# A fused attention and quantised feed-forward block: loads paced behind the rows of maxima, x plus bias added early into another buffer, biases in common steps, first-layer tiles rounded two at a time

## The chip, the cores and the metric

The kernel runs on one core of one Trainium2 chip. The metric is the device time in microseconds (us) of one execution. The profiler also records one execution; its span is the time from the first to the last instruction.

## The reference

`x` has 16 blocks of 128 rows with 256 columns; `ctx` has 16 blocks of 128 rows with 64 columns (keys and values are both `ctx`). Everything is float32.

```
x = x + attention(layernorm(x), ctx, ctx) @ Wc.T + bc
        # 16 heads of 16 columns in 4 groups; a group shares 16 columns of ctx as key and value
        # probs = softmax(q k^T / 4)
x = x + ffn(layernorm(x))
        # ffn: y = fake_quant(x, s1, -8..7);  W1, W2: fake_quant with max|W| / 7, -8..7
        # b1, b2: fake_quant with s1*sw1, s2*sw2
        # h = fake_quant(relu(y @ W1.T + b1), s2, 0..15);  out = h @ W2.T + b2      (1024 hidden columns)
```

## The kernel before

Five engines run streams of their own that are written out by hand and meet at semaphores: TensorE (`pe`), VectorE (`dve`), ScalarE (`act`), GpSimd (`pool`) and SyncE (`sp`), which only issues DMAs. Nothing reorders them: each engine does its list in the order of the text. All lists are loops over periods p = 0 to 15 with some code behind them; in period p the attention of block p begins, and the rest of blocks p-1 to p-4 and the feed-forward of earlier blocks fill it.

One block b goes through these stations:

- `stats1`, or `sums1` and `squares1` on ScalarE with `mean1` and `root1` on GpSimd: mean and root of the first layernorm, two blocks at a time by the table `SUMS`. `norm1` writes Q.
- `q_turn` (TensorE, period b-1) transposes Q into the bank P_QT, `q_out` (ScalarE) copies it to QT.
- `scores(p, j)`, j = 0 and 1, is TensorE's pair of tasks on the halves of the four banks P_S: `maxima(p, j)` makes scores of block p with the queries in rows, `exponents(p, j)` makes those of block p-2 with the keys in rows, into the other half.
- `row_max(b, j)` (VectorE) takes the negated row maxima of 1024 columns, `turn_max` transposes them into NMT, and SyncE's `maxima(b)` moves them by four small DMAs (QT<-NMT, "the rows of maxima") into a spare row of QT, so that the exponents come out with their maximum subtracted. `exponents` of block b in period b+2 waits for all four.
- `exps` (ScalarE) makes PR, `attend` (TensorE, period b+3) P_AT, `divide` (VectorE; AS, RSUM, ON, ONT) normalises, `project` (TensorE) multiplies by Wc into P_PJ, `add_x` (VectorE) adds X into X1. Before, X has by then had the bias bc added in place by GpSimd (L412), one block in each period.
- `rstd2`, `norm2`, `round2` (GpSimd; VE2, RS2, NM2, RQ2, YA, YB, YR) normalise and round. `turn(n)` transposes a group of blocks (n = 0: blocks 0 to 3) into P_QT, `turned` copies to YT.
- `hidden(i)` multiplies by one eighth of W1 (tile i; eight tiles for a group), `relu(i)` (ScalarE) writes tile i into one of four buffers HF, `quantise(i)` (VectorE) rounds it into HM. `whole(k)` multiplies HM by W2 for block k, `result(k)` adds it to X1 into X, `store(k)` sends it out.

The places of these are tables: `HID[p]` lists the tiles of period p (first list between `scores(p, 0)` and `scores(p, 1)`, second behind the projection), `UNITS[p]` the blocks of `whole`, `SEARCH[p]` the pieces of the weights whose maximum `abs_max` takes, `SCALE[p]` the pieces that `w_scaled` (ScalarE) and `w_int` (GpSimd) scale and round. `max_over_rows` and `scales_of_weights` (VectorE) turn the maxima into scales in periods 4 and 5. `biases` and `correction` prepare the two biases on GpSimd; `relu(0)` waits for the first bias. All tiles `hidden(0)` to `hidden(16)` use the one bank P_H, so each waits for the relu before it. `IDLES` are matmuls of zeros. W1, W2, Wc, the scales and the biases are loaded from ScalarE's queue, everything else from SyncE's.

## Time and profile before

| | |
|---|---|
| median of 3 runs | 159.73 us (158.37 to 159.94) |
| the profiled execution | 159.38 us |
| its span | 156.8 us |
| TensorE / VectorE busy | 129.6 (83%) / 118.6 (76%) us |
| ScalarE / GpSimd busy | 89.5 (57%) / 86.1 (55%) us |
| mean granted clock of TensorE | 0.975 |
| loaded and stored by DMA | 9.14 MB |

The shares are averages over stages with different limits, so the timeline (all instructions in order of time, with the idle time of the engine before each and what ended it) says more here than the sums. Starts are in microseconds from the start of the span. Around the span, 2.6 us of the execution lie outside it.

### The profile page before, as it was taken

To read this page: it belongs to the slowest core of one execution; us is meant where nothing else is said; L and a number is where in the kernel's file an instruction comes from. 1 tells how busy PE (TensorE), PEld (TensorE's weight loads), DVE (VectorE), ACT (ScalarE), POOL (GpSimd) and SP (SyncE) were. 2 spreads that over 40 slices of the span, in tenths; PEclk is the share of its full clock that TensorE was granted. 3 is DMA by queue.
4 is the path that set the end of the run, shared out by engine and by line. 5 is a ranking of instruction groups with operands and counts; after the bars stand their busy time and mean duration, and the time that the engine had idled before them with its cause. 6 is when DMAs were issued, how large, how long until landed. Compare 5 with 4: busy or idle time off the path is not lost.

```text
span 156.8 us, 3525 instructions
## 1 busy us (share of the span) xinstructions
PE 129.6 (83%) x1188; PEld 80.6 (51%) x1188; DVE 118.6 (76%) x250; ACT 89.5 (57%) x151; POOL 86.1 (55%) x210
## 2 busy tenths in 40 slices
PE   7995498977868893797889789998877999889992
PEld 2573173735545572444355747575632435458760
DVE  4589119999799996679797877989997467965752
ACT  3135148638396871968565336666654856357770
POOL 3454505185828988898984888627264433652000
PEclk9999569999999999999999999999999999999998
DMA  4999960000000000000000010101010000102211
GB/s 112 263 360 411 361 209 2 0 6 7 2 0 6 2 1 2 1 6 1 6 0 2 0 44 0 40 1 35 1 41 2 2 33 0 38 33 69 100 67 67
DMA packets 7927, 9.14 MB, mean 58 GB/s; under 512 B 3171, under 2 KB 5862, under 8 KB 7910
## 3 DMA queue, kind: packets, MB, share of 16 engines
q1 hardware_dynamic: 5600, 6.56, 12.8%
q10 hardware_dynamic: 2310, 2.37, 4.4%
q8 instruction: 9, 0.15, 0.4%
q14 instruction: 8, 0.07, 0.1%
HBM read 6.69 MB, written 2.10 MB: 56 GB/s over the span
## 4 chain that ended last, share of the span: by engine, by line
PE 48%; DVE 20%; ACT 9%; POOL 8%; issue 7%; DMA 3%; SPq 1%; DVEq 0%; POOLq 0%; ACTq 0%
DVE NMAX L481 8%; PE P_S L743 8%; PE P_PJ L802 6%; PE P_S L738 6%; PE P_H L830 6%; PE P_AT L840 4%; PE P_S L840 4%; ACT HF L645 4%; DMA QT<-NMT 3%; PE P_AT L789 3%; PE P_PJ L874 3%; DVE AMX L451 2%; PE P_QT L733 2%; PE P_QT L830 2%; DVE HM L522 2%
## 5 line engine op out<-in xcount | busy, mean ns | idle before, releaser
L481 DVE TENSOR_REDUCE NMAX<-P_S 128x8 f32<-128x1024 f32 x32 | 38.4, 1206 | 10.9 <-PE P_S L738 10.7
L610 ACT ACTIVATE PR<-P_S 128x1024 f32<-128x1024 f32 x32 | 32.7, 1022 | 24.2 <-PE P_S L743 24.2
L743 PE MATMUL P_S<-QT,KT 32*128 32x512 f32 x128 | 38.0, 668 | 7.9 <-DVE NMAX L481 3.9
L738 PE MATMUL P_S<-KT,QT 32*128 32x128 f32 x512 | 36.8, 287 | 0.5 <-ACT QT L615 0.5
L738 PEld LDWEIGHTS P_S<-KT,QT 32*128 32x128 f32 x512 | 31.3, 190 | 2.0 <-ACT QT L615 2.0
L645 ACT ACTIVATE HF<-P_H,B,SC 128x512 f32<-128x512 f32 (+1 forms) x28 | 20.0, 716 | 18.6 <-PE P_H L830 18.4
L522 DVE TENSOR_SCALAR HM<-HF 128x512 f32<-128x512 f32 (+1 forms) x40 | 16.5, 418 | 9.8 <-ACT HF L645 9.3
L743 PEld LDWEIGHTS P_S<-QT,KT 32*128 32x128 f32 x128 | 10.3, 191 | 21.6 <-issue 17.2
L802 PE MATMUL P_PJ<-WCT,ONT 128*128 128x256 f32 x64 | 17.3, 392 | 3.5 <-DVE ONT L514 3.4
L830 PE MATMUL P_H<-YT,W1T 128*128 128x512 bf16 (+1 forms) x56 | 15.0, 350 | 5.5 <-ACT HF L645 4.4
L789 PE MATMUL P_AT<-PR,V 128*32 128x512 f32 x128 | 17.1, 604 | 1.6 <-DVE X L526 1.5
L358 POOL TENSOR_SCALAR VE<-MV 128x1 f32<-128x1 f32 x16 | 3.3, 205 | 20.3 <-DVE MV L499 19.6
L615 ACT COPY QT<-P_QT 128x512 f32<-128x512 f32 x16 | 9.3, 583 | 9.0 <-PE P_QT L733 8.9
L802 PEld LDWEIGHTS P_PJ<-WCT,ONT 128*128 128x128 f32 x64 | 10.9, 190 | 6.2 <-DVE ONT L514 5.1
L504 DVE STREAM_TRANSPOSE AS<-P_AT 128x512 f32<-128x512 f32 x16 | 11.3, 708 | 1.8 <-PE P_AT L789 1.7
L830 PEld LDWEIGHTS P_H<-YT,W1T 128*128 128x128 bf16 x56 | 4.4, 97 | 15.2 <-issue 11.8
L412 POOL TENSOR_TENSOR X<-X,BC 128x256 f32<-128x256 f32 x16 | 11.9, 745 | 0.0
L376 POOL TENSOR_SCALAR YA<-X,NM,RQ 128x256 f32<-128x256 f32 x16 | 9.6, 601 | 1.7
L733 PE MATMUL P_QT<-IDF,Q 128*128 128x128 f32 x64 | 10.4, 286 | 0.2 <-ACT YT L636 0.2
L360 POOL TENSOR_TENSOR RS<-VE,HALF 128x1 f32<-128x1 f32 x16 | 9.8, 609 | 1.3
L306 POOL TENSOR_SCALAR VE<-SSQ 128x2 f32<-128x2 f32 x6 | 1.1, 191 | 14.8 <-ACT JUNK L629 14.6
L508 DVE TENSOR_TENSOR ON<-AS,RSUM 128x256 f32<-128x256 f32 x16 | 8.7, 547 | 0.6
(110 smaller groups left out, 212.7 us busy)
## 6 DMA issues: line engine op xcount, KB each, us to landing
out_x<-X SPq DMA_DIRECT2D x16, 128.0 KB, 1.8
X<-in_x SPq DMA_DIRECT2D x3, 512.0 KB, 6.9
W1R<-in_w1t ACTq DMA_DIRECT2D x2, 512.0 KB, 7.9
W2R<-in_w2t ACTq DMA_DIRECT2D x2, 512.0 KB, 7.7
QT<-NMT SPq DMA_DIRECT2D x64, 2.0 KB
...
```

What stands on the lines that cost most here:

```text
L412: pool.tensor_tensor(X[:, p - 1, :], X[:, p - 1, :], BC[:, :], ALU.add).then_inc(xb_done, 1)
L481: vec.tensor_reduce(NMAX[:, b % 2, 2 * HG * j:2 * HG * (j + 1)].rearrange("p (g h) -> p g h", h=HG), P_S[:, 2 * j:2 * j + 2, :].rearrange( ...
L522: vec.tensor_scalar(HM[:, place, f, at], HF[:, i % 4, 0:size(n) * S], UMAX, HMAGIC, ALU.min, ALU.add).then_inc(hm_done, 1)
L610: sc.activation(PR[:, b % 2, 2 * j:2 * j + 2, :], P_S[:, 2 * j:2 * j + 2, :], ACT.Exp).then_inc(pr_done, 1)
L645: sc.activation(HF[:, i % 4, 0:size(i // NF) * S], h_bank(i), ACT.Relu, bias=B12[:, f:f + 1], scale=SC[:, CH:CH + 1]).then_inc(relu_done, 1)
L733: last = tr(P_QT[:, hh * S:(hh + 1) * S], Q[:, b % RING, hh, :, :].rearrange("p g d -> p (g d)"), IDF[:, :])
L738: return mm(P_S[:, g, hh * S:(hh + 1) * S], QT[rows, b % RING, hh, :], KT[rows, b, :], start=True, stop=True, tile_position=(32 * g, 0))
L743: return mm(P_S[:, g, :], KT[rows, b, :], QT[rows, b % RING, :, :].rearrange("p h s -> p (h s)"), start=True, stop=True, tile_position=(32 ...
L789: last = mm(P_AT[32 * g:32 * (g + 1), :], V1[:, b, g, :], PR[:, b % 2, g, :], start=True, stop=True, tile_position=(0, 32 * g))
L802: last = mm(P_PJ[:, D:2 * D], ONT[:, b % 2, j, :], WCT[:, j, :], start=(j == 0), stop=(j == DH - 1))
L830: last = mm(h_bank(i), W1T[:, j, f * 128:(f + 1) * 128], YT[:, place, j, at], start=(j == 0), stop=(j == DH - 1))
L840: mm(o_bank(k), low_half(HM[:, place, f, a:a + S]), W2T[:, f, :], start=(f == 0), stop=False)
```

## The change

- SyncE issues seven loads at the start instead of ten. The bias bc, the other parts of x, the keys and the values follow behind the rows of maxima of blocks 0 to 5. ScalarE issues the two halves of W2 in periods 1 and 2 instead of period 0, the biases in period 3 instead of 1. Of the rows of maxima of block 0, two are issued by SyncE and two by ScalarE.
- GpSimd adds bc into X1 instead of X, four blocks in each of periods 1 to 4, and none later. `add_x` reads X1.
- `biases` does the eight columns of b1 and the 256 of b2 in common steps: 9 in all instead of 13, one of them split in two, in periods 6 and 7 instead of 6 to 9; `relu(0)` waits for all nine. `rstd2` loses an operation, `correction` one of six.
- `squares1` has its own table. Sums and squares of the last blocks come in periods 7, 9 and 10. `SEARCH` is 3, 3, 2 pieces instead of 2, 3, 3, `SCALE` 3, 3, 2 pieces in periods 5 to 7 instead of 2, 2, 1, 1, 2 in periods 5 to 9.
- Tiles 1, 3, 6 and 14 go to P_AT or P_QT (`ASIDE`), so that they don't wait for the relu before them. `HID` has them earlier. The next user of the bank waits for their relu.
- VectorE rounds two tiles with one instruction; `result` stands ahead of `add_x`, `max_over_rows` ahead of the second `row_max` of period 4. The column sums and `total` are in period 9 instead of 10. In period 2 the exponents stand ahead of the maxima, as in the others.

```diff
-        HID.update({8: ([], [0, 1]), 9: ([2], [3, 4]), 10: ([5], [6, 7]), 12: ([], [8]),
-                    13: ([9], [10]), 14: ([11], [12]), 15: ([13], [14, 15])})
+        HID.update({8: ([], [0, 1]), 9: ([2, 3], [4]), 10: ([5, 6], [7]), 12: ([], [8]),
+                    13: ([9], [10]), 14: ([11], [12]), 15: ([13, 14], [15])})
+        ASIDE = {1: P_AT, 3: P_QT, 6: P_QT, 14: P_QT}
...
+        BIAS = {6: range(0, 4), 7: range(4, 9)}
+        ADDS = {1: range(0, 4), 2: range(4, 8), 3: range(8, 12), 4: range(12, 16)}
+        SUMS = {0: (4, 6), 1: (6, 8), 2: (8, 10), 3: (10, 12), 4: (12, 14), 9: (14, 16)}
+        SQUARES = {1: (4, 6), 2: (6, 8), 3: (8, 10), 4: (10, 12), 7: (12, 14), 10: (14, 16)}
...
-                if there(p - 1):
-                    pool.wait_ge(q_done, p)
-                    pool.tensor_tensor(X[:, p - 1, :], X[:, p - 1, :], BC[:, :], ALU.add).then_inc(xb_done, 1)
+                for b in ADDS.get(p, ()):
+                    if b == 0:
+                        pool.wait_ge(bc_in, 16)
...
+                    pool.tensor_tensor(X1[:, b, :], X[:, b, :], BC[:, :], ALU.add).then_inc(xb_done, 1)
...
-                vec.tensor_tensor(X1[:, b, :], P_PJ[:, D:2 * D], X[:, b, :], ALU.add).then_inc(x1_done, 1)
+                vec.tensor_tensor(X1[:, b, :], P_PJ[:, D:2 * D], X1[:, b, :], ALU.add).then_inc(x1_done, 1)
...
-                vec.tensor_scalar(HM[:, place, f, at], HF[:, i % 4, 0:size(n) * S], UMAX, HMAGIC, ALU.min, ALU.add).then_inc(hm_done, 1)
+                vec.tensor_scalar(HM[:, place, f:f + n, at], HF[:, i % 4:i % 4 + n, 0:size(k) * S], UMAX, HMAGIC,
+                                  ALU.min, ALU.add).then_inc(hm_done, n)
...
+            FIRST_PAIR = {9: 0, 11: 6}
+            LAST_PAIR = {9: 2, 10: 4, 13: 8, 14: 10, 15: 12}
...
-                    act.wait_ge(bias_steps, 7)
+                    act.wait_ge(bias_steps, 9)
...
+            def first_maxima():
+
+                act.wait_ge(nmt_done, 1)
+                for q in range(2, 4):
+                    act.dma_start(QT[HD::32, 0, :, 32 * q:32 * q + 32], NMT[32 * q:32 * q + G * HG, 0, :]).then_inc(nm_row[0], 16)
```

The order moves at three places of which the prediction speaks. The first is SyncE's list up to the rows of maxima of block 1; V1 and KT are values and keys. Before:

```order
L231 DMA X<-in_x 128x1024
L255 DMA BC<-in_bc 128x256
L239 DMA V1<-in_v1 128x512
L231 DMA X<-in_x 128x1024
L235 DMA KT<-in_kt 128x512
L266 DMA QT<-NMT 4x4x32 x4
L231 DMA X<-in_x 128x1024
L235 DMA KT<-in_kt 128x1024
L239 DMA V1<-in_v1 128x512
L266 DMA QT<-NMT 4x4x32 x4
```

And now:

```order
L239 DMA X<-in_x 128x1024
L247 DMA V1<-in_v1 128x512
L278 DMA QT<-NMT 4x4x32 x2
L252 DMA BC<-in_bc 128x256
L239 DMA X<-in_x 128x1024
L278 DMA QT<-NMT 4x4x32 x4
L243 DMA KT<-in_kt 128x512
L239 DMA X<-in_x 128x1024
L278 DMA QT<-NMT 4x4x32 x4
```

The bias, 1024 columns of x and 512 of the keys have moved behind the first rows of maxima, the last loads behind the second ones.

The second place is GpSimd from the rounding of block 2 (period 6) to that of block 3 (period 7), which TensorE's `turn(0)` waits for. Before, where RS1 and VE1 are `root1`, Q is `norm1` and the B12 and TB rows are `biases`:

```order
L385 TENSOR_SCALAR YR<-YB 128x256
L412 TENSOR_TENSOR X<-X,BC 128x256
L371 TENSOR_SCALAR W1T<-W1R 128x2x256 x2
L325 TENSOR_TENSOR B12<-B12,SC 128x8
L327 TENSOR_SCALAR TB<-B12 128x8
L329 TENSOR_TENSOR B12<-B12,TB 128x8
L331 TENSOR_SCALAR TB<-TB 128x8
L333 TENSOR_TENSOR B12<-B12,TB 128x8
L335 TENSOR_SCALAR B12<-B12 128x8
L337 TENSOR_TENSOR B12<-B12,SC 128x8
L306 TENSOR_SCALAR VE1<-SSQ1 128x2
L308 TENSOR_TENSOR RS1<-VE1,HALF 128x2
```

And now, up to the same norm of block 9 and the statistics of block 3:

```order
L398 TENSOR_SCALAR YR<-YB 128x256
L384 TENSOR_SCALAR W1T<-W1R 128x2x256
L384 TENSOR_SCALAR W2T<-W2R 128x512 x2
L337 TENSOR_TENSOR B12<-B12,SC 128x8
L339 TENSOR_TENSOR B12<-B12,SC 128x256
L341 TENSOR_SCALAR TB<-B12 128x264
L343 TENSOR_TENSOR B12<-B12,TB 128x264
L327 TENSOR_SCALAR Q<-X,NM1,RS1 128x16x16
L375 TENSOR_SCALAR VE2<-MV2,SC 128x1
L376 TENSOR_SCALAR NM2<-MV2 128x1
L378 TENSOR_TENSOR RQ2<-VE2,HALF 128x1
```

The add and the root are gone from here; the seven small steps of a bias have become four, three of them wide, and one more piece of the weights is rounded.

The third place is TensorE from the end of period 8 to the middle of period 9, with the waits. Before:

```order
L830 MATMUL P_H<-YT,W1T 128x512 [waits scales,wq_done,yts_done]
L830 MATMUL P_H<-YT,W1T 128x512
L830 MATMUL P_H<-YT,W1T 128x512 [waits relu_done,yts_done]
L830 MATMUL P_H<-YT,W1T 128x512
L743 MATMUL P_S<-QT,KT 128x512 [waits red_done,nm_row3]
L743 MATMUL P_S<-QT,KT 128x512
L738 MATMUL P_S<-KT,QT 128x128 [waits pr_done,qts_done]
L738 MATMUL P_S<-KT,QT 128x128 x7
L789 MATMUL P_AT<-PR,V 32x512 [waits as_done,pr_done]
L789 MATMUL P_AT<-PR,V 32x512 x3
```

And now:

```order
L855 MATMUL P_H<-YT,W1T 128x512 [waits scales,wq_done,yts_done]
L855 MATMUL P_H<-YT,W1T 128x512
L855 MATMUL P_AT<-YT,W1T 128x512 [waits as_done,yts_done]
L855 MATMUL P_AT<-YT,W1T 128x512
L764 MATMUL P_S<-QT,KT 128x512 [waits red_done,nm_row3]
L764 MATMUL P_S<-QT,KT 128x512
L759 MATMUL P_S<-KT,QT 128x128 [waits pr_done,qts_done]
L759 MATMUL P_S<-KT,QT 128x128 x7
L808 MATMUL P_AT<-PR,V 32x512 [waits relu_done,as_done,pr_done]
L808 MATMUL P_AT<-PR,V 32x512 x3
```

Tile 1 has lost its wait for the relu, and the attention of period 9 has gained it.

## Rows read from the trace of the kernel before

**Rows 1.** The page: busy time, share of the span and instructions of each engine.
```profile
PE 129.6 (83%) x1188; PEld 80.6 (51%) x1188; DVE 118.6 (76%) x250; ACT 89.5 (57%) x151; POOL 86.1 (55%) x210
```

**Rows 2.** Timeline, periods 0 to 2: start, us, engine, line, operation, idle before <-releaser.
```profile
10.54 2.40 SPq L266 DMA_DIRECT2D QT<-NMT  x4
...
13.75 1.28 DVE L451 TENSOR_REDUCE AMX<-W1R 128x1 f32<-128x512 f32 x2 [0.26 <-DMA W1R<-in_w1t]
...
14.95 1.22 DVE L481 TENSOR_REDUCE NMAX<-P_S 128x8 f32<-128x1024 f32 x1
...
17.70 2.08 PE L743 MATMUL P_S<-QT,KT 32*128 32x512 f32 x4 [3.80 <-DMA QT<-NMT]
...
22.99 1.23 DVE L481 TENSOR_REDUCE NMAX<-P_S 128x8 f32<-128x1024 f32 x1 [6.83 <-PE P_S L738]
```

**Rows 3.** The chain that ended last, at the same place: start, us, what.
```profile
12.42 5.24 DMA QT<-NMT
```

**Rows 4.** The page: a small load, KB and us from issue to landing.
```profile
KT<-in_kt SPq DMA_DIRECT2D x1, 64.0 KB, 2.0
```

**Rows 5.** Windows of 2 us: window, length, busy time of each engine, PEclk, DMA share, GB/s.
```profile
16.00:18.00 2.00, 0.30 (x2) 0.30 (x4) 0.16 (x1) 0.16 (x2) 1.83 (x4) 0.50 1.01 344
...
20.00:22.00 2.00, 2.00 (x15) 1.33 (x15) 0.00 (x0) 0.85 (x1) 0.00 (x0) 0.50 1.00 313
```

**Rows 6.** Timeline, VectorE: the first row maximum of blocks 3, 6, 8, 9, 11, 12.
```profile
26.13 1.22 DVE L481 TENSOR_REDUCE NMAX<-P_S 128x8 f32<-128x1024 f32 x1
...
47.09 1.23 DVE L481 TENSOR_REDUCE NMAX<-P_S 128x8 f32<-128x1024 f32 x1 [0.24 <-PE P_S L738]
...
58.43 1.23 DVE L481 TENSOR_REDUCE NMAX<-P_S 128x8 f32<-128x1024 f32 x1 [0.21 <-PE P_S L738]
...
68.68 1.21 DVE L481 TENSOR_REDUCE NMAX<-P_S 128x8 f32<-128x1024 f32 x1
...
85.38 1.23 DVE L481 TENSOR_REDUCE NMAX<-P_S 128x8 f32<-128x1024 f32 x1
...
92.21 1.22 DVE L481 TENSOR_REDUCE NMAX<-P_S 128x8 f32<-128x1024 f32 x1
```

**Rows 7.** Timeline, period 4: TensorE waits for the maximum of the weights.
```profile
38.46 0.33 PE L918 MATMUL P_H<-IDF,MXB 128*128 128x128 f32 x1 [0.66 <-DVE MXB L458]
```

**Rows 8.** Timeline, periods 6 to 8: block 3's statistics, its GpSimd work, the turn.
```profile
52.35 0.18 DVE L499 BATCH_NORM_AGGREGATE MV<-ST 128x2 f32<-128x6 f32 x1
...
58.63 0.19 POOL L358 TENSOR_SCALAR VE<-MV 128x1 f32<-128x1 f32 x1
...
61.83 0.62 PE L816 MATMUL P_QT<-IDB,YR 128*128 128x128 bf16 x8 [2.44 <-POOL YR L385]
```

**Rows 9.** Timeline, TensorE: tiles 1, 4 and 15, which wait for a relu.
```profile
66.63 0.59 PE L830 MATMUL P_H<-YT,W1T 128*128 128x512 bf16 x2 [0.96 <-ACT HF L645]
...
74.92 0.59 PE L830 MATMUL P_H<-YT,W1T 128*128 128x512 bf16 x2 [1.56 <-ACT HF L645]
...
119.72 0.59 PE L830 MATMUL P_H<-YT,W1T 128*128 128x512 bf16 x2 [0.96 <-ACT HF L645]
```

**Rows 10.** Groups by line: GpSimd's additions of bc and its roots; busy us, mean ns.
```profile
L412 POOL TENSOR_TENSOR X<-X,BC 128x256 f32<-128x256 f32 x16 | 11.9, 745 | 0.0
...
L308 POOL TENSOR_TENSOR RS<-VE,HALF 128x2 f32<-128x2 f32 x6 | 4.2, 703 | 0.5
```

**Rows 11.** The line of VectorE's ON: duration in ns, min/median/max.
```profile
L508 DVE TENSOR_TENSOR ON<-AS,RSUM x16: 424/426/989, 28.3 to 135.7; 128x256 f32<-128x256 f32 x16
```

**Rows 12.** Timeline, periods 14 to 16: attention, an ON beside an addition, projection, scores.
```profile
106.31 1.06 PE L789 MATMUL P_AT<-PR,V 128*32 128x512 f32 x8 [0.46 <-DVE X L526]
...
108.56 0.72 POOL L412 TENSOR_TENSOR X<-X,BC 128x256 f32<-128x256 f32 x1
108.58 0.99 DVE L508 TENSOR_TENSOR ON<-AS,RSUM 128x256 f32<-128x256 f32 x1
...
117.20 1.13 PE L802 MATMUL P_PJ<-WCT,ONT 128*128 128x256 f32 x4 [1.08 <-DVE ONT L514]
...
120.24 1.13 PE L743 MATMUL P_S<-QT,KT 32*128 32x512 f32 x4
```

More of the change, by code:

```diff
@@ L191, in h_bank @@
         def h_bank(i):
-            t = P_H if i <= 2 * NF or i % 2 == 0 else P_QT
+            if i <= 2 * NF:
+                t = ASIDE.get(i, P_H)
+            else:
+                t = P_H if i % 2 == 0 else P_QT
             return t[:, 0:size(i // NF) * S]
         def h_before(i):
-            return i - 1 if i <= 2 * NF else i - 2 if i > 2 * NF + 1 else -1
+            if i > 2 * NF + 1:
+                return i - 2
+            return max((j for j in range(i) if j not in ASIDE), default=-1) if i not in ASIDE and i != 2 * NF + 1 else -1
         def turn_bank(n):
@@ L264, in maxima @@
                 sp.wait_ge(nmt_done, b + 1)
-                for q in range(4):
+                for q in range(2 if b == 0 else 4):
                     sp.dma_start(QT[HD::32, r, :, 32 * q:32 * q + 32], NMT[32 * q:32 * q + G * HG, b % 2, :]).then_inc(nm_row[r], 16)
@@ L538, in _ @@
             stats1(2, 4)
[L539 removed]
+            FIRST_PAIR = {9: 0, 11: 6}
+            LAST_PAIR = {9: 2, 10: 4, 13: 8, 14: 10, 15: 12}
             for p in range(NB):
[L541 to L542 removed]
+                if p in FIRST_PAIR:
+                    quantise(FIRST_PAIR[p])
                 row_max(p, 0)
@@ L547, in _ @@
                     divide(p - 3)
+                if p == 4:
+                    max_over_rows()
                 row_max(p, 1)
                 turn_max(p)
-                if p == 4:
-                    max_over_rows()
+                for k in UNITS[p]:
+                    result(k)
                 if there(p - 3):
@@ L554, in _ @@
                     aggr2(p - 3)
-                for i in HID[p][0]:
-                    quantise(i)
-                for k in UNITS[p]:
-                    result(k)
+                if p in LAST_PAIR:
+                    quantise(LAST_PAIR[p])
                 for w, c in SEARCH.get(p, ()):
@@ L574, in _ @@
             aggr2(13)
-            quantise(17)
+            quantise(16)
             divide(14)
+            result(5)
             quantise(18)
-            result(5)
-            quantise(19)
             add_x(14)
             aggr2(14)
+            divide(15)
             quantise(20)
-            divide(15)
-            quantise(21)
             result(6)
@@ L746, in scores @@
             def scores(p, j):
-                if (p, j) == (2, 0):
-                    maxima(p, j)
-                    exponents(p, j)
-                else:
-                    exponents(p, j)
-                    maxima(p, j)
+                exponents(p, j)
+                maxima(p, j)
             def exponents(p, j):
@@ L818, in turn, with hidden @@
                 last.then_inc(turn_done, 1)
-            def hidden(i):
+            def hidden(i, period=NB):
                 n, f = divmod(i, NF)
@@ L898, in _ @@
                 for i in HID[p][0]:
-                    hidden(i)
+                    hidden(i, p)
                 idle(p, 0)
@@ L912, in _ @@
                 for i in HID[p][1]:
-                    hidden(i)
+                    hidden(i, p)
                 idle(p, 1)
```

138 lines of the change are left out of this document (71 added, 67 removed).

## The prediction

> **What bounds the kernel now.** The busy times come first: TensorE is busy for 83% of the span and VectorE for 76% [rows 1], so neither is full, and what counts is where each waits for the other. The chain of waits shows one transfer of 5.24 us near the start [rows 3]. The timeline of that place shows TensorE standing 3.80 us until the rows of maxima of block 0 land, and VectorE 6.83 us [rows 2]. The windows show the granted clock at 0.50, the lower of its two levels, from 16 to 22 us, behind the time in which TensorE had stood [rows 5]. From period 3 on I read the timeline by the first row maximum of each block [rows 6]: a plain period is a loop of `scores(p, 0)`, row maximum, `scores(p, 1)`, transposes and projection, 5.7 us long (47.09 to 58.43 is two of them). It is longer where something else comes last: GpSimd's rounding at the turn, 2.44 us in period 8 [rows 8]; the relu before each tile, 0.96 to 1.56 us [rows 9]; a result that VectorE does late, 0.46 us, and a projection that waits 1.08 us for VectorE's ONT in period 15 [rows 12]. So the bound moves: DMA, then VectorE, GpSimd, ScalarE, VectorE.
>
> I walk the new lists with the old durations from mark to mark. Marks are the starts of first row maxima.
>
> **To block 3.** Before, the last of the four rows is issued by 12.94 (10.54 and 2.40) and lands at 17.66 [rows 2, 3], behind the loads that stand ahead of it. With 0.9 MB of them gone from SyncE's queue and the 1 MB of W2 gone from ScalarE's, little is left ahead. Two rows go out on SyncE by 11.8; ScalarE has two sums first and issues its two by about 11.9. A small load takes 2.0 us to land [rows 4]: 13.9. This is the one transfer that I price by another one; from below it is 1.2 us sooner (two issues less in a row), from above it gains nothing but the four issues' overlap and lands at 17. VectorE is then the later one anyway: from 13.6 three searches at 0.64 each (half of 1.28, [rows 2]) end at 15.6, row maximum to 16.8, `scores(2, 1)` of 1.1 to 17.9, row maximum to 19.3, transposition and three more searches to 21.5. Block 3 begins at 21.5 instead of 26.13: **4.6 us**. It includes the clock: the exponents took 2.08 us there where they take 1.13 at full clock [rows 2, 12], and a stand of 1 us twice instead of 3.80 once should leave it up. If the rows land at 15, this term loses 1; if the clock falls all the same, it loses about 2.5 (2.08 against 1.13 in each of three tasks).
>
> **To block 6.** One search less in period 3 (0.64) against one more small operation (0.2): 0.4. In period 4 TensorE's wait of 0.66 for the maximum over rows [rows 7] goes, but VectorE does that work sooner on its own path: 0.3. An ON that meets an addition is gone in period 5: 0.3. Together **1.0**, block 6 at 41.5.
>
> **Block 8 and the turn.** Periods 6 and 7 have nothing that changes: block 8 at 52.8. The statistics of block 3 were there at 52.53, and GpSimd began on them only at 58.63 [rows 8]: it is 6 us behind. In periods 5 to 7 it now loses three additions at 0.72 to 0.745 (2.2, [rows 10, 12]), two roots (0.70 each, and as estimates 0.3 for each one's other step, [rows 10]: 2.0) and one small operation in each of three `rstd2`; the four additions of period 4 (2.9 instead of 0.7) and a wait for the squares of blocks 8 and 9 push the other way, and the bias steps of period 6, fewer but wide, cost about as much as before. Walked through, block 3 is rounded at 53.7, and TensorE is ready for the turn at 53.8. So the **2.44** goes, with a margin of 0.1 only; each microsecond that GpSimd is later comes back in full. What is late next is `relu(0)`: it waits for the ninth bias step, which I find at 57.6, behind two pieces of weights and five steps, and the tile is ready at 57.7.
>
> **To blocks 9 and 11.** Tile 1 no longer waits 0.96, but the relu of both must end before the pair is rounded, ahead of block 9's row maximum: 57.75, two relus, the pair, so 60.0 or **0.6** more than the turn gives. A pair is one instruction on twice the columns; I price it at 0.15 less than two, between 0 (twice the work) and 0.25 (a fixed part less). Behind it TensorE needs 7.2 us to block 10, with the column sums, and VectorE 7.4 to block 11, with two pairs in a row: 14.6 against 16.70 (68.68 to 85.38), **2.1**. The waits of 1.56 and 0.96 go, ScalarE's three relus between exponentials come in their place.
>
> **To the scores of period 16.** Block 12: no wait for the correction and the result ahead of `add_x`, 6.3 instead of 6.83, **0.5**. Then 92.21 to 120.24 is 28.0. Attention's waits of 0.46 go (three of about this size), but there VectorE's own list fills 7.1 us, so half of it only comes through, plus 0.15 for each pair. ON took 0.99 in periods 14 and 15 where an addition ran beside it and 0.42 else [rows 11, 12]: 0.57 twice. In period 15 tile 14 runs ahead and tile 15's wait of 0.96 goes, as does the 1.08 in front of the projection: that period takes 6.0 instead of 8.5. Sum 25.2, **2.8**.
>
> **The tail** stays as it is: `divide(15)` ahead of a rounding gives 0.2, the pair 32 and 33 delays `part(32)` by 0.3. Rounding two tiles at once there is hidden behind TensorE otherwise.
>
> **What costs.** The additions now lie in periods 1 to 4, where VectorE is the bound. ON beside one took 0.99 instead of 0.42, and an addition of 0.72 took 0.57 of it [rows 11, 12]. Between none and 2.3 (four ON at 0.57) I take 0.5, since each of them meets a pause between two additions as often as one, and 0.5 for pairs of tiles that meet a GpSimd operation: **-1.0**. The Trainium skill ("SBUF — State Buffer", SBUF: two separate sides) says that a VectorE operation with two SBUF inputs and a GpSimd one never share the port pair: whoever comes second is blocked until the other has ended. By that rule the four additions in a row could hold each ON of periods 3 and 4 in full, which is the upper end of 2.3; the trace agrees with the blocking (0.99 is 0.57 of waiting and 0.42 of work).
>
> The sum is 4.6 + 1.0 + 2.4 + 0.6 + 2.1 + 0.5 + 2.8 - 1.0 = 13.0. The profiled execution took 159.38 us (span 156.8, 2.6 around it), 0.35 below the median of 159.73; it becomes 146.4. I say 146.5.
>
> **Rivals.**
> - GpSimd stays the bound at the turn. For it: a margin of 0.1, the additions and a wait for ScalarE's squares in period 4. Against: some 5 us of work less in periods 5 to 7. With the turn, and then the ninth bias step in front of `relu(0)`, 2 to 3 us late: 149.5. Chance 0.2.
> - The start doesn't heal: rows of maxima land at 16 or later, or the clock falls to half as it did before [rows 5]. 3.5 to 4 of the 4.6 stay away: 150.5. Chance 0.12.
> - Periods 9 to 15 don't shrink, because VectorE's list, which is hardly shorter, is the loop there: the 2.1 and 2.8 stay away, 151.4. Chance 0.08.
> - Slower. The additions and the waits leave TensorE thin in periods 2 to 8, and the clock stays at the lower level, as it did for 6 us after one stand. At half clock the four large tasks of a plain period (1.13, 1.06, 1.13, 1.13, [rows 12]) cost 4.4 us more each period. The 13 us are gone after three such periods; from the fourth it is slower than before, 161 with four to 170 with six. Against it: periods 3 to 8 had such pauses before as well, and the two windows at half clock [rows 5] lie behind the one long stand only. Chance 0.04.
> - The change does what it says but moves nothing beyond the start, because another wait takes each place: 155. Chance 0.03.
>
> **How the numbers follow.** The forecast of 144.5 to 148.5 has 0.53. The rivals at 149.5, 150.5 and 151.4 have 0.40 between them. The range goes from 143.5 (no cost at the port, pairs at 0.25 less) to 151.5, which leaves out some 0.15. A difference under 1% can't be told here; faster by more has 0.94 (everything up to 158.1), within it 0.02, slower by more 0.04.
>
> **What the changed profile would show.** TensorE's first wait on QT<-NMT under 1 us and no slice of its clock at half; block 3's first row maximum at about 21.5, block 6's at 41.5, block 8's at 52.8, block 9's at 60, block 11's at 74.6, with 0.5 to 1 more each for the port; no wait of the turn on YR; ON at 0.42 from period 5 on; the last scores near 107. The prediction is wrong if VectorE's searches wait for W2, which is now loaded in periods 1 and 2 just ahead of its use, or if ScalarE's issues of DMAs (some 0.5 us each) make exponentials late.

## The result, and the profile after

| | before | after |
|---|---|---|
| median of 4 runs | 159.35 us (158.37 to 159.94) | 147.39 us (145.74 to 147.86) |
| the profiled execution, its span | 159.38, 156.8 us | 147.86, 144.9 us |

The ratio is 0.9238, with a 95% interval of 0.9171 to 0.9306: faster by 7.6%, where 146.5 was forecast. The profiled execution is the slowest of its four. The one whose mean granted clock was 1.0 took 145.74 (span 143.9), the three with 0.961 to 0.988 took 146.98 to 147.86 (spans 144.0 to 145.9).

First the page: busy time of TensorE and VectorE, and TensorE's granted clock in 40 slices.

```profile
PE 128.0 (88%) x1180; PEld 81.7 (56%) x1188; DVE 113.7 (78%) x233; ACT 89.3 (62%) x151; POOL 84.9 (59%) x189
...
PEclk9999556999999999999999999999999999999998
```

TensorE works almost as long as before [rows 1] in a span that is 11.9 shorter. But two slices of its clock stand at 5 and one at 6. The marks that answer to [rows 6] and to the last row of [rows 12] are, in the timeline, the first row maxima of blocks 3, 6, 8, 9, 11 and 12, and the scores of period 16:

```profile
24.46 1.23 DVE L493 TENSOR_REDUCE NMAX<-P_S 128x8 f32<-128x1024 f32 x1 [0.82 <-PE P_S L759]
...
44.59 1.23 DVE L493 TENSOR_REDUCE NMAX<-P_S 128x8 f32<-128x1024 f32 x1 [0.24 <-PE P_S L759]
...
56.13 1.23 DVE L493 TENSOR_REDUCE NMAX<-P_S 128x8 f32<-128x1024 f32 x1 [0.24 <-PE P_S L759]
...
63.29 1.21 DVE L493 TENSOR_REDUCE NMAX<-P_S 128x8 f32<-128x1024 f32 x1
...
77.23 1.22 DVE L493 TENSOR_REDUCE NMAX<-P_S 128x8 f32<-128x1024 f32 x1
...
83.43 1.22 DVE L493 TENSOR_REDUCE NMAX<-P_S 128x8 f32<-128x1024 f32 x1
...
107.97 1.13 PE L764 MATMUL P_S<-QT,KT 32*128 32x512 f32 x4
```

Each stage is the difference of two marks; before minus after is its gain. The last column gives the prediction's steps, its 1.0 for the port apart.

| stage | before | after | gain | predicted |
|---|---|---|---|---|
| start to block 3 | 26.13 | 24.46 | 1.67 | 4.6 |
| block 3 to 6 | 20.96 | 20.13 | 0.83 | 1.0 |
| block 6 to 8 | 11.34 | 11.54 | -0.20 | 0 |
| block 8 to 9 | 10.25 | 7.16 | 3.09 | 3.04 |
| block 9 to 11 | 16.70 | 13.94 | 2.76 | 2.1 |
| block 11 to 12 | 6.83 | 6.20 | 0.63 | 0.5 |
| block 12 to scores of period 16 | 28.03 | 24.54 | 3.49 | 2.8 |
| from there to the span's end | 36.56 | 36.93 | -0.37 | -0.1 |
| sum | | | 11.90 | 13.9 - 1.0 |

So one stage is 2.9 short. The others together give 10.2, where 9.3 and, with the port, 8.3 was forecast. The start reads as follows. In the chain of waits the two rows of maxima that ScalarE issues are the last:

```profile
10.28 1.40 ACTq L675
...
11.72 2.73 DMA QT<-NMT
```

In the timeline of TensorE, the multiplications of zeros ahead of the wait, the first exponents and maxima behind it, and the next two tasks of the kind:

```profile
11.64 0.81 PE L899 MATMUL P_H<-IDLE 128*128 128x512 bf16 x3
...
14.49 1.22 PE L764 MATMUL P_S<-QT,KT 32*128 32x512 f32 x2 [2.04 <-DMA QT<-NMT]
...
18.15 1.22 PE L764 MATMUL P_S<-QT,KT 32*128 32x512 f32 x2 [0.51 <-DVE NMAX L493]
...
22.18 1.22 PE L764 MATMUL P_S<-QT,KT 32*128 32x512 f32 x2
```

And the windows of the start, whose columns are stretch, length, busy time (instructions) by engine, granted clock, DMA share and GB/s:

```profile
12.00:14.00 2.00, 0.46 (x3) 0.00 (x0) 1.97 (x4) 0.68 (x2) 0.00 (x0) 1.00 0.39 75
14.00:16.00 2.00, 1.51 (x16) 1.51 (x18) 0.95 (x2) 1.72 (x8) 0.20 (x1) 0.53 0.75 197
16.00:18.00 2.00, 1.64 (x12) 0.51 (x6) 1.22 (x1) 1.02 (x1) 2.00 (x4) 0.50 0.69 237
...
22.00:24.00 2.00, 2.00 (x21) 1.80 (x20) 1.64 (x3) 1.80 (x9) 1.19 (x3) 0.50 0.60 164
24.00:30.00 6.00, 5.75 (x63) 3.43 (x59) 5.33 (x10) 4.03 (x10) 4.40 (x8) 0.97 0.30 78
```

The stand of 3.80 before [rows 2] is one of 2.04 now, and the rows land 3.2 sooner, at 14.45 instead of 17.66. But the clock is at its lower level for ten microseconds instead of some seven (16 to 23, of which [rows 5] shows two windows), and it covers all three tasks of scores on the way to block 3: pairs of instructions that take 0.70 elsewhere take 1.22.

At the turn, GpSimd's last rounding of block 3 and TensorE's transposes; then the ninth bias step, the first relu, the first pair of tiles:

```profile
56.73 0.41 POOL L398 TENSOR_SCALAR YR<-YB 128x256 f32<-128x256 f32 x1
...
57.19 0.62 PE L835 MATMUL P_QT<-IDB,YR 128*128 128x128 bf16 x8
...
60.62 0.20 POOL L353 TENSOR_TENSOR B<-B,SC 128x8 f32<-128x8 f32 x1
...
61.08 0.78 ACT L655 ACTIVATE HF<-P_H,B,SC 128x512 f32<-128x512 f32 x1 [0.66 <-PE P_H L855]
...
62.63 0.74 DVE L535 TENSOR_SCALAR HM<-HF 128x1024 f32<-128x1024 f32 x1 [0.87 <-ACT HF L655]
```

The wait of 2.44 [rows 8] is gone; YR is ready at 57.14, about when TensorE comes to it. TensorE's longest sums of waits are now these (microseconds, times, longest):

```profile
PE P_S L764 <- DVE NMAX L493: 4.3, 7, 1.1
PE P_PJ L821 <- DVE ONT L526: 2.4, 6, 0.9
PE P_S L764 <- DMA QT<-NMT: 2.0, 1, 2.0
```

No tile waits for a relu and no attention for X any more, as they did in [rows 9] and [rows 12]. Last, the line of ON, which answers to [rows 11], three ONs with what GpSimd does beside them, and the groups of the additions and of the rounding of tiles (40 single ones took 16.5 us before):

```profile
L520 DVE TENSOR_TENSOR ON<-AS,RSUM x16: 424/442/673, 26.6 to 123.3; 128x256 f32<-128x256 f32 x16
```

```profile
26.20 1.60 POOL L427 TENSOR_TENSOR X<-X,BC 128x256 f32<-128x256 f32 x2
...
26.63 0.58 DVE L520 TENSOR_TENSOR ON<-AS,RSUM 128x256 f32<-128x256 f32 x1
...
33.30 0.55 POOL L389 TENSOR_SCALAR YA<-X,NM,RQ 128x256 f32<-128x256 f32 x1
33.45 0.67 DVE L520 TENSOR_TENSOR ON<-AS,RSUM 128x256 f32<-128x256 f32 x1
...
52.38 0.41 POOL L341 TENSOR_SCALAR TB<-B 128x264 f32<-128x264 f32 x1
52.41 0.66 DVE L520 TENSOR_TENSOR ON<-AS,RSUM 128x256 f32<-128x256 f32 x1
```

```profile
L535 DVE TENSOR_SCALAR HM<-HF 128x1024 f32<-128x1024 f32 (+2 forms) x22 | 11.8, 545 | 8.3 <-ACT HF L655 5.3
...
L427 POOL TENSOR_TENSOR X<-X,BC 128x256 f32<-128x256 f32 x16 | 11.3, 737 | 4.7 <-DMA BC<-in_bc 4.7
```

### The profile page after: what moved, and what is told of

Read it like the earlier page. It is cut to its first block, busy times and chain, and to the rows that moved or that the text cites. A ratio compares the mean times of both kernels' runs of the same rounds, so it can differ in the third digit from the quotient of the medians.

```text
span 144.9 us, 3476 instructions
## 1 busy us (share of the span) xinstructions
PE 128.0 (88%) x1180; PEld 81.7 (56%) x1188; DVE 113.7 (78%) x233; ACT 89.3 (62%) x151; POOL 84.9 (59%) x189
## 4 chain that ended last, share of the span: by engine, by line
PE 50%; DVE 26%; issue 8%; POOL 5%; ACT 5%; DMA 3%; ACTq 1%; DVEq 0%; POOLq 0%
DVE NMAX L493 11%; PE P_S L759 9%; PE P_S L764 8%; PE P_PJ L821 7%; PE P_H L855 5%; PE P_AT L865 5%; PE P_AT L808 4%; PE P_S L865 4%; DVE AS L516 3%; DVE ON L520 3%; PE P_QT L754 2%; PE P_QT L855 2%; ACT YT L646 2%; DMA QT<-NMT 2%; DVE ONT L526 2%
## 5 line engine op out<-in xcount | busy, mean ns | idle before, releaser
L620 ACT ACTIVATE PR<-P_S 128x1024 f32<-128x1024 f32 x32 | 32.8, 1024 | 21.4 <-PE P_S L764 21.2
L764 PE MATMUL P_S<-QT,KT 32*128 32x512 f32 x128 | 38.9, 683 | 6.6 <-DVE NMAX L493 4.3
L759 PE MATMUL P_S<-KT,QT 32*128 32x128 f32 x512 | 38.8, 297 | 0.5 <-ACT QT L625 0.5
L759 PEld LDWEIGHTS P_S<-KT,QT 32*128 32x128 f32 x512 | 33.0, 199 | 1.5 <-ACT QT L625 1.5
L655 ACT ACTIVATE HF<-P_H,B,SC 128x512 f32<-128x512 f32 (+1 forms) x24 | 16.9, 706 | 13.4 <-PE P_H L855 13.2
L375 POOL TENSOR_SCALAR VE<-MV,SC 128x1 f32<-128x1 f32 x16 | 5.8, 364 | 22.9 <-DVE MV L511 22.1
L535 DVE TENSOR_SCALAR HM<-HF 128x1024 f32<-128x1024 f32 (+2 forms) x22 | 11.8, 545 | 8.3 <-ACT HF L655 5.3
L855 PE MATMUL P_H<-YT,W1T 128*128 128x512 bf16 (+1 forms) x40 | 10.9, 338 | 1.6 <-ACT YT L646 0.8
L655 ACT ACTIVATE HF<-P_QT,B,SC 128x256 f32<-128x256 f32 (+1 forms) x15 | 9.9, 659 | 2.4 <-PE P_QT L855 2.4
L378 POOL TENSOR_TENSOR RQ<-VE,HALF 128x1 f32<-128x1 f32 x16 | 9.3, 579 | 0.0
L865 PE MATMUL P_AT<-W2T,HM 128*128 128x256 bf16 x56 | 8.5, 274 | 0.7 <-DVE HM L535 0.6
```

What stands on the lines that cost most here:

```text
L535: vec.tensor_scalar(HM[:, place, f:f + n, at], HF[:, i % 4:i % 4 + n, 0:size(k) * S], UMAX, HMAGIC, ALU.min, ALU.add).then_inc(hm_done, n)
L620: sc.activation(PR[:, b % 2, 2 * j:2 * j + 2, :], P_S[:, 2 * j:2 * j + 2, :], ACT.Exp).then_inc(pr_done, 1)
L655: sc.activation(HF[:, i % 4, 0:size(i // NF) * S], h_bank(i), ACT.Relu, bias=B12[:, f:f + 1], scale=SC[:, CH:CH + 1]).then_inc(relu_done, 1)
L759: return mm(P_S[:, g, hh * S:(hh + 1) * S], QT[rows, b % RING, hh, :], KT[rows, b, :], start=True, stop=True, tile_position=(32 * g, 0))
L764: return mm(P_S[:, g, :], KT[rows, b, :], QT[rows, b % RING, :, :].rearrange("p h s -> p (h s)"), start=True, stop=True, tile_position=(32 ...
L855: last = mm(h_bank(i), W1T[:, j, f * 128:(f + 1) * 128], YT[:, place, j, at], start=(j == 0), stop=(j == DH - 1))
```

## The experiments

The start varies: the first row maximum of block 0 begins at 7.65 to 8.25 from profile to profile, and the clock stays down for longer or shorter. So beside the time the table has the span behind block 3's first row maximum, which leaves the start out. Times compare through the ratio to the kernel before on the same chip. "Low clock" is read from windows of 2 us.

| kernel | median us | ratio (95%) | block 3 | rest of the span | low clock |
|---|---|---|---|---|---|
| before | 159.35 | 1 | 26.13 | 130.7 | 16 to 23 |
| changed | 147.39 | 0.9238 (0.9171, 0.9306) | 24.46 | 120.4 | 14 to 24 |
| zeros_stand | 144.26 | 0.9026 (0.8958, 0.9094) | 22.41 | 120.2 | none |
| zeros_wide | 144.09 | 0.9024 (0.8957, 0.9090) | 22.06 | 120.3 | none |
| before_zeros | 157.01 | 0.9805 (0.9736, 0.9874) | 24.32 | 130.4 | none |
| rows_one_queue | 147.04 | 0.9212 (0.9142, 0.9281) | 23.60 | 120.4 | 15 to 22 |
| loads_early | 147.44 | 0.9216 (0.9138, 0.9295) | 25.27 | 120.6 | 16 to 23 |
| adds_late | 147.10 | 0.9173 (0.9104, 0.9241) | 22.84 | 121.5 | 15 to 18 |
| sums_old | 150.04 | 0.9384 (0.9316, 0.9452) | 23.92 | 124.8 | 17 to 23, 61 to 64 |
| one_bank | 150.18 | 0.9323 (0.9239, 0.9408) | 23.48 | 124.4 | 16 to 22 |
| result_late | 147.91 | 0.924, of the medians alone | 23.28 | 121.7 | 15 to 22 |
| singles | 146.37 | 0.9112 (0.9041, 0.9182) | 24.00 | 120.0 | 17 to 23 |
| zeros_some_singles | 143.57 | 0.8990 (0.8944, 0.9037) | 22.07 | 119.7 | none |
| zeros_searches | 143.12 | 0.8963 (0.8919, 0.9007) | 21.16 | 119.8 | none |

### Is it the clock that the start lost?

```diff
-        IDLES = {0: (0, 2), 1: (0, 3), 2: (2, 2), 3: (2, 1), 4: (2, 0)}
+        IDLES = {0: (0, 2), 1: (0, 12), 2: (2, 2), 3: (2, 1), 4: (2, 0)}
```

> The changed kernel with nine more multiplications of zeros at the end of period 1 (12 instead of 3, about 0.22 us each), which fill the 2.04 us in which TensorE stands for the rows of maxima of block 0. The rows land no sooner. Theory (the first term missed 2.9 us because the granted clock fell to its lower level from 14 to 24 us): the clock stays at its upper level, each of the three score tasks behind the stand takes 1.1 to 1.2 instead of 2.1 to 2.3, and the first row maximum of block 3 starts at 21.5 to 22.3 instead of 24.46; the time falls by 2 to 3, to about 145. Rival (VectorE's searches or the landing of the rows hold period 2 and 3, and the clock costs nothing there): block 3 at 24 or later, and 147.4. Second rival (the clock falls in the two pauses behind as well, with or without the stand): block 3 at 23 to 24, 146.5.

TensorE's first exponents behind the zeros, and two windows:

```profile
15.24 0.70 PE L764 MATMUL P_S<-QT,KT 32*128 32x512 f32 x2 [0.34 <-DMA QT<-NMT]
```

```profile
14.00:16.00 2.00, 1.66 (x20) 0.96 (x19) 1.50 (x3) 2.00 (x8) 0.00 (x0) 1.00 0.42 52
16.00:18.00 2.00, 1.10 (x16) 0.52 (x10) 1.22 (x1) 1.22 (x3) 1.36 (x3) 1.00 0.94 340
```

The rows landed 0.8 later than in the changed kernel here (0.5 of it because the whole program began later), and block 3 still came 2.05 sooner, at 22.41, with the clock at its upper level throughout: pairs take 0.70 again. All of it reached the end, as the rest of the span is the same. The theory holds; both rivals fall. The share of the clock in the missing 2.96 (24.46 against 21.5) is thus at least 2.05, and 2.4 by the next kernel, in which the rows were there by 14.36, as in the changed one.

The time fell by 3.1, the profiled span only by 2.3. The rest lies outside the span: 1.8 to 1.9 us in every execution with the zeros, 1.8 to 3.1 without them; no trace shows why. Nor is the clock all that differs between executions: the changed kernel's one with the clock at 1.0 had a span of 143.9, still a microsecond more than any here (141.9 to 142.8). What its start looked like stays open, as no trace of it was kept.

```diff
-        IDLES = {0: (0, 2), 1: (0, 3), 2: (2, 2), 3: (2, 1), 4: (2, 0)}
+        IDLES = {0: (0, 2), 1: (0, 12), 2: (5, 4), 3: (4, 3), 4: (2, 0)}
```

> As the kernel with nine more multiplications of zeros in period 1, and further ones in the pauses of periods 2 and 3 (5 and 4 instead of 2 and 2, 4 and 3 instead of 2 and 1). If the pauses of 0.5 to 1 us behind the stand also bring the clock down, this one keeps it up where the other doesn't, and is 1 to 2 us faster than it. If the clock is up already, the further zeros stand in front of the next task for up to 0.4 us in a period: the same or 0.5 slower.

Block 3 at 22.06, the time the same within 0.2: the short pauses behind the stand didn't need filling, and filling them cost nothing. What held block 3 here is another wait. From the timeline of VectorE, the searches of period 2 in W2:

```profile
20.86 1.28 DVE L463 TENSOR_REDUCE AMX<-W2R 128x1 f32<-128x512 f32 x2 [0.44 <-DMA W2R<-in_w2t]
22.06 1.21 DVE L493 TENSOR_REDUCE NMAX<-P_S 128x8 f32<-128x1024 f32 x1
```

Without these 0.44, block 3 would have begun at about 21.6 (an estimate). That is the sign "VectorE's searches wait for W2" that the prediction named; in the changed kernel the slower start hid it. So the clock's fall alone, with W2 there in time, is some 2.8 by estimate (24.46 less 21.6).

Did the same cost lie in the kernel before? The same edit there, with 20 multiplications of zeros in period 1.

> The kernel before, with 20 instead of 3 multiplications of zeros in period 1, which fill the 3.80 us in which TensorE stands for the rows of maxima of block 0; nothing else of the change. Theory (the clock's fall behind that stand was a cost of its own there too): the granted clock stays at its upper level, the rows land at 17 to 18 as before, and the score tasks of about 2.1 behind it take 1.1: two of them lay on the path, so block 3 begins at 24 to 24.7 instead of 26.13 and the time falls by 1.5 to 2.2, to about 158. Rival (the transfer hid it): block 3 at 26, no change.

Block 3 at 24.32 instead of 26.13, 157.01. The clock's fall was a cost of 1.8 us before as well (the ratio's interval ends at 0.9874, so the gain is there, but whether it is 2% isn't settled), and the prediction's 4.6 counted it as healed.

### What did the loads give?

In the first kernel SyncE issues all four rows of block 0:

```diff
-                for q in range(2 if b == 0 else 4):
+                for q in range(4):
...
-                    first_maxima()
```

> The changed kernel with all four rows of maxima of block 0 issued by SyncE (ScalarE issues none). In the changed kernel two issues on ScalarE took 2.02 us while SyncE issued its own two in 1.26, so the two queues hardly overlapped. Theory (the split gains little): the last row lands at 14.4 to 15.0 instead of 14.45, TensorE stands 2.0 to 2.6 us, and the time is within 0.5 of the changed kernel. Rival (the split is what brought the rows forward): they land at 15.7 or later, 1.2 us more, 148.6.

The exponents began at 14.80 instead of 14.49, the time is the same. Two issues on ScalarE took 2.02 us beside SyncE's two in 1.26, four on SyncE alone take 2.2 to 2.4. The Trainium skill ("DMA: Bandwidth & Descriptors", Issuing engines are not separate DMA queues) says that issuing from several engines saves only the sequencer's time for the issues; here even that was 0.3 us.

In the second the loads stand where they were:

```diff
                 if p == 0:
-                    sp.dma_start(BC[:, :], bc.rearrange("(a n) -> a n", a=1).to_broadcast([S, D])).then_inc(bc_in, 16)
-                    load_x(4)
+                    load_x(5)
+                    load_k(3)
+                    load_v(1)
...
                 if p == 0:
                     first_maxima()
+                    load_w2(0)
+                    load_w2(1)
```

> The changed kernel with the loads as before the change: BC, the fifth part of X and the third of KT ahead of the rows of maxima on SyncE, both halves of W2 in period 0 on ScalarE; the split of the rows stays. Theory (the pacing is worth what the start gained, 1.67 us, as rows land 3.2 us sooner and the lower clock was there before too): the rows land at 17 to 17.7, block 3 starts at 26 to 27.5, the time is 149 to 150. Rival (GpSimd's additions wait in period 1 for BC and later for parts of X, and early loads help them, so that later stages gain): 148 or less. If the additions held up the start in this kernel, it is above 150.

The exponents began at 15.86, so the rows landed just before, not at 17: 1.4 later than with the pacing, 0.4 of it because the program began later. Block 3 came 0.8 later than in the changed kernel, whose clock stayed down for ten microseconds; it came 1.7 to 2.0 later than in the paced kernels whose clock stayed down for seven as here (23.28 to 23.60 in rows_one_queue, one_bank and result_late). So by the marks the pacing is worth some 1.3 to 1.6 at a like clock (an estimate). The time is 147.44, the same: the expectation of 149 to 150 was wrong, and as this kernel's ratio and the changed one's overlap almost wholly, the times can't tell what the pacing gives. Of the 3.2 by which the rows land sooner than before, some 1.8 are not the pacing's; by which other edit they come no run tells apart.

### What freed the turn?

```diff
-        ADDS = {1: range(0, 4), 2: range(4, 8), 3: range(8, 12), 4: range(12, 16)}
+        ADDS = {p: range(p - 1, p) for p in range(1, NB + 1)}
```

> The changed kernel with the additions of the bias where they were: one in each period from 1 on (that of block p-1 in period p), still from X into X1. Theory (GpSimd's being ahead at the turn rests on the early additions): periods 5 to 7 each do one more of 0.74 us, so the rounding of block 3 comes up to 2.2 us later and TensorE waits for YR in period 8 by 1.2 to 2.2, as the margin of the changed kernel is 0; ON meets an addition again in periods 14 and 15, 0.57 each if it lies on the path. Periods 3 and 4 gain 0 to 0.5. Time 148.5 to 150. Rival (the early additions cost as much at the port as they give): 147.4 or less.

The turn came as soon behind block 8's mark (54.42) as in the changed kernel, 1.08 against 1.06, so the theory falls. What was late instead is the ninth bias step, ahead of the first relu, and then attention:

```profile
55.50 0.62 PE L835 MATMUL P_QT<-IDB,YR 128*128 128x128 bf16 x8
...
60.08 0.78 ACT L655 ACTIVATE HF<-P_H,B,SC 128x512 f32<-128x512 f32 x1 [1.35 <-POOL B L353]
...
61.67 1.07 PE L808 MATMUL P_AT<-PR,V 128*32 128x512 f32 x8 [0.80 <-ACT HF L655]
```

Period 8 is 0.66 longer, periods 9 to 15 are 0.5 longer, and periods 3 to 5 only 0.09 shorter (20.04 against 20.13). That 0.09 is what the additions cost at the port. So the early additions are worth 1.0 in the profile behind block 3. In the time it doesn't show (147.10): block 3 came 1.6 sooner here, with the clock down for three microseconds instead of ten.

The additions don't matter at the turn because GpSimd waits in periods 5 and 6 anyway, for the weights that ScalarE scales: 0.55 and 0.99 in the changed kernel, 0.18 and 0.70 here. Before the change it waited longest (this row of before isn't among those shown above):

```profile
46.66 1.32 POOL L371 TENSOR_SCALAR W1T<-W1R 128x512 bf16<-128x512 f32 x2 [2.92 <-ACT W1R L652]
```

ScalarE had 1.79 us of squares and sums ahead of these weights. The next kernel puts them back:

```diff
-        SUMS = {0: (4, 6), 1: (6, 8), 2: (8, 10), 3: (10, 12), 4: (12, 14), 9: (14, 16)}
-        SQUARES = {1: (4, 6), 2: (6, 8), 3: (8, 10), 4: (10, 12), 7: (12, 14), 10: (14, 16)}
+        SUMS = {p: (2 * p + 4, 2 * p + 6) for p in range(6)}
+        SQUARES = {p + 1: SUMS[p] for p in SUMS}
```

> The changed kernel with ScalarE's sums and squares, and so GpSimd's roots, in the periods in which they were before (two blocks of sums in each of periods 0 to 5, their squares one period later). Additions, biases and scales stay as changed. Theory: the run with late additions showed that the additions don't set when block 3 is rounded (YR came 1.03 us behind block 8's first row maximum with them and 1.01 without), because GpSimd waits for ScalarE's scaled weights in period 6; what freed the turn is that ScalarE no longer does 1.79 us of sums and squares ahead of the first weights in period 5, and that GpSimd has two roots less. So here TensorE waits for YR in period 8 by 1.5 to 2.5 us, block 9 comes as much later, and the time is 149 to 150. Rival (the biases' common steps or the weights' new periods freed it): no wait on YR over 0.5 us, 147.4 to 148.

GpSimd's first piece of weights, and the turn:

```profile
44.09 2.03 POOL L384 TENSOR_SCALAR W1T<-W1R 128x512 bf16<-128x512 f32 x3 [2.35 <-ACT W1R L662]
...
59.63 0.62 PE L835 MATMUL P_QT<-IDB,YR 128*128 128x128 bf16 x8 [1.96 <-POOL YR L398]
```

The wait on YR is back with 1.96, and block 8 to 9 takes 10.41, as long as before the change. The windows show why more than the wait came back:

```profile
58.00:60.00 2.00, 0.37 (x7) 0.37 (x8) 1.69 (x4) 0.00 (x0) 1.82 (x4) 1.00 0.01 1
60.00:62.00 2.00, 2.00 (x27) 1.67 (x25) 0.28 (x1) 1.55 (x2) 1.83 (x5) 0.74 0.04 8
62.00:64.00 2.00, 2.00 (x8) 1.60 (x7) 1.16 (x2) 1.17 (x2) 1.62 (x5) 0.50 0.00 0
```

Behind this stand the clock fell too, and the second half of period 8 took 5.41 instead of 3.95. With ScalarE's fuller periods 6 and 7, blocks 6 to 8 took 12.67, another 1.1. The profiled execution is the longest of its four (151.66; 149.45 to 150.33 the others), so the clock's share may be absent from the others. The tables of sums and squares, not that of the additions, free the turn. The biases' common steps and the weights' new periods are in this kernel too, so they alone don't; whether the turn needs them as well no run tells.

### Banks, results, pairs

All tiles of the first two groups in one bank:

```diff
-        ASIDE = {1: P_AT, 3: P_QT, 6: P_QT, 14: P_QT}
+        ASIDE = {}
```

> The changed kernel with all first-layer tiles of the first two groups in the one bank P_H (none aside in P_AT or P_QT), so that tiles 1, 3, 6 and 14 wait for the relu of the tile ahead of them. Before the change such waits took 0.96 to 1.56 us of TensorE's time. Theory (TensorE is the bound in those periods, VectorE waits for it): 0.7 to 1 us for tile 1, as much for 3, 6 and 14, together 2.5 to 4: 150 to 151.5, block 9 a microsecond later, block 11 one to two more. Rival (VectorE's list fills these periods and hides a wait of TensorE): 147.5 to 148.5.

The rest of the span is 4.0 longer, and TensorE's waits name it:

```profile
PE P_H L855 <- ACT HF L655: 3.8, 4, 1.0
```

Four waits of 0.96 came through almost whole: 0.86 in block 8 to 9, 2.1 in 9 to 11, 0.9 in block 12 to the scores of period 16. The intervals of this kernel's ratio and the changed one's overlap, so the waits and the marks carry this, and not the times.

The results of blocks 0 to 3 behind the addition of x and its statistics:

```diff
-                for k in UNITS[p]:
-                    result(k)
                 if there(p - 3):
                     add_x(p - 3)
                     aggr2(p - 3)
+                for k in UNITS[p]:
+                    result(k)
```

> The changed kernel with VectorE's results of periods 11 to 14 behind its addition of x and the statistics, as before, instead of ahead of them. Theory (the result's place is the 0.46 that attention waited for X in the periods with a second-layer tile, and part of the 0.5 of period 11): attention of periods 12 to 15 waits 0.4 to 0.5 for X again, in all 1.5 to 2: 149 to 149.5. Rival (another wait takes its place, or VectorE's list hides it): 147.4 to 148.

```profile
82.63 1.06 PE L808 MATMUL P_AT<-PR,V 128*32 128x512 f32 x8 [0.56 <-DVE X L540]
```

The wait for X is back, and the rest of the span is 1.3 longer: 0.2 in block 11 to 12, 1.2 from there up to the scores of period 16. Less than the 1.5 to 2 expected, and in the time it can't be told from the changed kernel.

Every pair rounded by two instructions:

```diff
+                if n == 2:
+                    quantise(i, 1)
+                    quantise(i + 1, 1)
+                    return
```

> The changed kernel with every pair of tiles rounded by two instructions in the same place (the order of the work and the banks stay as changed). The 22 instructions of the changed kernel took 11.8 us, the 40 before 16.5: 0.26 for each of 18 pairs. Theory (VectorE's list is the loop in periods 9 to 15 and the pair's price lies on it): seven or eight pairs there give 1.8 to 2.1 back, the tail hides the rest or gains 0.2, and the time is 149 to 149.5; block 9 to the scores of period 16 takes 46.5 instead of 44.68. Rival (ScalarE's relus or TensorE end last there): within 0.5 of 147.4.

Here the theory falls: it is not slower, the rest of the span is 0.4 shorter. The rival, another engine ending last in these periods, comes nearer, but allowed for no gain. From block 9's mark to the second row maximum of period 15 the singles lose 0.50 (43.62 against 43.12). But the first pair waited for its second relu, and block 8 to 9 takes 6.79 instead of 7.16; and from that row maximum to the end it is 38.06 instead of 38.49. That a pair there delays the matmuls that need its first tile is my reading, and no run takes it alone. A pair saved 0.26 of VectorE's time, and the marks show what it cost in these two places.

### A version that beats both

The last two put this together. The first has the wide zeros, and the first pair and all tiles from 16 on rounded one at a time:

```diff
+                if n == 2 and (i == 0 or i >= 16):
+                    quantise(i, 1)
+                    quantise(i + 1, 1)
+                    return
```

> A version meant to beat both: the changed kernel with the wide multiplications of zeros (12 in period 1, 5 and 4 in period 2, 4 and 3 in period 3), the first pair of tiles and all tiles from 16 on rounded one at a time, pairs kept for tiles 2 to 15. The stage marks of the kernel of singles gave 0.37 in period 8 and 0.43 behind period 15, and lost 0.50 between; the zeros gave 144.1. If both add up: 143.3. If the tail's 0.43 came from the pairs of periods 14 and 15 or from chance: 143.7 to 144.1.

The second also has the searches and the loads moved:

```diff
-        SEARCH = {1: [(0, 0), (0, 1), (0, 2)], 2: [(0, 3), (1, 0), (1, 1)], 3: [(1, 2), (1, 3)]}
+        SEARCH = {1: [(0, 0), (0, 1), (0, 2), (0, 3)], 2: [(1, 0), (1, 1)], 3: [(1, 2), (1, 3)]}
...
                 if p == 1:
                     load_k(2)
-                    load_x(5)
                 if p == 2:
+                    load_x(5)
...
-                if p == 1:
-                    act.dma_start(WCT[:, :, :], wct).then_inc(wct_in, 16)
                 if p in (1, 2):
                     load_w2(p - 1)
+                if p == 1:
+                    act.dma_start(WCT[:, :, :], wct).then_inc(wct_in, 16)
```

> As the version with wide zeros and some single roundings, and the searches of the weights as four, two and two in periods 1, 2 and 3 instead of three, three and two, the first half of W2 issued ahead of WCT in period 1, and the last part of X issued one period later, to land W2 sooner. In the kernel with wide zeros VectorE stood 0.70 us behind the searches of period 1 and 0.44 for W2 in period 2, so a search of 0.64 fits into period 1 for nothing and period 2 loses it: 0.6 less, 142.7, if W2's first half lands by 19.9. If it lands at 20.8 as it did there, nothing changes: 143.3.

VectorE goes from the second row maximum of block 2 over two searches into block 3 without a wait:

```profile
18.47 1.23 DVE L493 TENSOR_REDUCE NMAX<-P_S 128x8 f32<-128x1024 f32 x1 [1.47 <-PE P_S L763]
...
19.86 1.24 DVE L463 TENSOR_REDUCE AMX<-W2R 128x1 f32<-128x512 f32 x2
21.16 1.23 DVE L493 TENSOR_REDUCE NMAX<-P_S 128x8 f32<-128x1024 f32 x1
```

143.57 and 143.12 us, where 143.3 and, if W2 landed in time, 142.7 were expected: the last is 0.8963 of the kernel before (0.8919 to 0.9007), an interval that lies below the changed kernel's. It is some 3% faster than the change. Between the two, and against the wide zeros alone, the intervals overlap; for them only the marks speak (0.6 us less behind block 3 from the singles, 0.9 in front of it from the searches and the sooner load, 0.44 of which is the wait for W2). The single roundings of the first pair gain 0.39 in block 8 to 9, and 0.24 of it is lost again from block 9 to 11 (14.19 against 13.95).

## Why the prediction was right, and where it wasn't

- **The total** of 146.5 lay 0.9 from the median, inside the range, and the direction was right. The reasons are less right than the number, and part of its closeness is luck: a term 2.9 too large was made up to 1.9 by others that came out better than forecast, the 1.0 for the port among them.
- **To block 3, forecast 4.6, measured 1.67: the mis-sized term.** The step that failed is that a stand of 1 us twice "should leave it up". TensorE stood 2.04 at one go, and the clock fell. Its zeros ended at 12.45, so that the landing at 13.9 that the prediction had would still have made it 1.5; the landing at 14.45 added the rest. The prediction gave the price of a fall as about 2.5 (its three tasks at 0.95 each are 2.85); with the clock held up block 3 came at 22.06 instead of 24.46, 2.4 less. Filling the stand showed it, in both kernels. Of the remaining 0.56, 0.44 is VectorE's wait for W2, and not the rows: VectorE began block 2's first row maximum at 15.69 there, against 15.6 in the prediction.
- **To block 6, forecast 1.0, measured 0.83.** The wait for the maximum over rows went as said. One ON of 0.67 in period 4 is in it, beside GpSimd's norm (YA) and not beside an addition; one of 0.58 in period 3 is the only one beside additions.
- **Block 6 to 8, forecast 0, measured -0.20.** An ON of 0.66 at 52.41 has a wide bias step beside it, where before no ON between 46 and 58 us took over 0.47. That fits the 0.20, but no run takes it alone. The prediction looked for the port's price beside the additions and the pairs only.
- **The turn, forecast 2.44 and 0.6, measured 3.09.** The size was right, and so was the margin near nothing. Half of the reason was not: I counted three additions less in periods 5 to 7 as 2.2, and they gave nothing at the turn, as GpSimd waited for ScalarE's weights instead. The squares and sums that leave ScalarE's period 5, with their roots, gave it. I had counted the roots and not the wait of 2.92 in front of the weights. The ninth bias step was ready at 60.82, and the tile at 61.0, so it was the close second that I named; with late additions it became the first.
- **Block 9 to 11, forecast 2.1, measured 2.76.** 2.1 is just what the second banks give here, and 0.5 is what the early additions give. TensorE's way to block 10 took the 7.2 that was forecast (7.17); VectorE's from there to block 11, put at 7.4, took 6.77.
- **Block 11 to 12 and to period 16, forecast 0.5 and 2.8, measured 0.63 and 3.49.** Of these the order of the results gave 1.3, tile 14 aside 0.9. The 0.57 twice for an ON beside an addition isn't in it as the additions' doing: with additions back in periods 14 and 15 no ON took over 0.66, and the stage was as long as in the changed kernel. What makes up the remainder no run tells apart.
- **The tail, forecast -0.1, measured -0.37.** The pairs cost 0.4 there, where 0.3 was allowed for one of them against 0.2 of gain.
- **The port, forecast -1.0.** ON took 0.67 at most and 0.442 in the median. The two in periods 3 and 4 took 0.4 more than 0.424 each would, near the 0.5 that was allowed, but moving the additions away gained only 0.09 in periods 3 to 5. And ON wasn't at 0.42 from period 5 on, as forecast: four of them, at 52.4, 58.3, 72.6 and 111.2 us, took 0.21 to 0.24 more, beside GpSimd's bias steps and its work on the second norm. By the rule of the Trainium skill ("SBUF — State Buffer", SBUF: two separate sides), that the second waits for the whole instruction of the first, up to 2.3 were open. No ON in the changed kernel's profile took more than 0.25 over the least; among the other profiles one took 0.82 (loads_early, period 3). The two met in part only.
- **The rivals.** Of "the start doesn't heal", the fall of the clock happened, the landing at 16 or later did not; 2.9 of the 4.6 stayed away, where the rival said 3.5 to 4. GpSimd as the bound, no shrinking of periods 9 to 15, and a clock that stays low for four periods did not come.
